# Chunks used by two graph layers at once: 2x2 blocks with seven products instead of eight

### Which function is being tuned?

```python
x = layernorm(x + (adj @ x) @ W0)
a = adj + eye(n); deg = a.sum(axis=1); dinv = where(deg > 0, deg ** -0.5, 0)
x = layernorm(x + ((dinv[:, None] * a * dinv[None, :]) @ x) @ W1)
```

### What does the change do?

A chunk used by both layers is taken as a 2x2 block matrix (two row halves of 512 by two tiles of 128 neighbours) times a 2x2 block of features (two tiles by two halves of 32 features). Two such chunks make a batch. Each layer's eight quarter products per chunk become seven, in the manner of Strassen and Winograd: VectorE forms four sums of the chunk's quarters in place (`sum_quads`) and four of the features (`mix`), and folds the seven sums of products once per block (`combine`). Every other use is also made of quarter products (stationary 128 x 32, PSUM quarter `2 * a + h`). The plan is new: all kept uses of a block stand ahead of its first batch, with other uses around them. SLOTS is 17 instead of 19; the loads remain 340 of 1 MB.

```diff
-SLOTS = 19
+BATCH = 2
+SLOTS = 17
+T_BUFFERS = 3
+FIRST_FILL = 7
+SECOND_FILL = 3
+LAST_FILL = 5
+QUARTER = 32
+ONE, KEPT, AGAIN, TURN = 3, 4, 5, 6
+D_BANK, E_BANK = (7, 1), (0, 2)
+P1, P2, P4 = (0, 2), (1, 3), ((2, 3), (0, 1))
+P3, P5, P6, P7 = (1, 3), (3, 1), (0, 2), (2, 0)
...
     for b in range(blocks):
+        fill = fill_of(b)
+        if b:
+            fill_with(take(fill, FIRST_FILL))
+            if b > 1:
+                for c in chunks(b - 1):
+                    step("use", 2, KEPT, b - 2, c)
+                end(2, KEPT, b - 2, False)
+                fill_with(take(fill, SECOND_FILL))
+            for c in chunks(b - 1):
+                step("use", 2, KEPT, b - 1, c)
+        batches = b * per_block // BATCH
+        left = sum(use[0] == "use" for use in fill) - (LAST_FILL if b == last else 0)
+        for n in range(batches):
+            step("direct", b, n)
+            if n:
+                step("sums", b, n - 1)
+            fill_with(take(fill, (n + 1) * left // batches - n * left // batches))
+        if batches:
+            step("sums", b, batches - 1)
+            steps.append(("combine", b))
+        fill_with(fill)
+        for j in (b + 1, b):
+            if j < blocks:
+                for c in chunks(j):
+                    step("use", 1, one_bank[b], b, c)
+        end(1, one_bank[b], b)
...
+            def use(layer, bank, s, c, first, last):
                 for k in range(CHUNK_TILES):
                     for a in range(2):
+                        for h in range(2):
+                            mm = product(bank, 2 * a + h,
+                                         yz[:, layer - 1, c * CHUNK_TILES + k, quarter(h)],
+                                         slots[:, s, k, COLS * a:COLS * a + COLS],
+                                         first and k == 0, last and k == CHUNK_TILES - 1)
                 return mm
+            def direct(i, n, slots_of, first, last):
+                for u, s in enumerate(slots_of):
+                    c = n * BATCH + u
+                    for layer in range(2):
+                        for k, where in enumerate((P1, P2)):
+                            product(D_BANK[layer], where[layer],
+                                    yz[:, layer, c * CHUNK_TILES + k, 0:QUARTER],
+                                    slots[:, s, k, 0:COLS], first and u == 0,
+                                    last and u == BATCH - 1)
+                pe.wait_ge(features_mixed, 4 * i + 4)
+                for layer in (1, 0):
+                    for u, s in enumerate(slots_of):
+                        mm = product(D_BANK[layer], P4[layer][u], mix_of(i, 3)[:, layer, u],
+                                     slots[:, s, 1, COLS:2 * COLS], first, last)
+                return mm
+            def sums(i, slots_of, first, last):
+                pe.wait_ge(quads_summed, 4 * i + 2)
+                for u, s in enumerate(slots_of):
+                    for layer in range(2):
+                        product(E_BANK[layer], P5[layer], mix_of(i, 0)[:, layer, u],
+                                slots[:, s, 1, COLS:2 * COLS], ...)
+                        product(E_BANK[layer], P7[layer], mix_of(i, 1)[:, layer, u],
+                                slots[:, s, 0, COLS:2 * COLS], ...)
+                pe.wait_ge(quads_summed, 4 * i + 4)
+                for u, s in enumerate(slots_of):
+                    tile = (batches[i][1] * BATCH + u) * CHUNK_TILES
+                    for layer in range(2):
+                        product(E_BANK[layer], P6[layer], mix_of(i, 2)[:, layer, u],
+                                slots[:, s, 0, 0:COLS], ...)
+                        mm = product(E_BANK[layer], P3[layer],
+                                     yz[:, layer, tile + 1, QUARTER:2 * QUARTER],
+                                     slots[:, s, 1, 0:COLS], ...)
+                return mm
...
+            def mix(i):
...
+                v.tensor_tensor(t1, f1, e1, ALU.subtract).then_inc(features_mixed, 1)
+                v.tensor_tensor(t3, f2, f1, ALU.subtract).then_inc(features_mixed, 1)
+                dve.wait_ge(features_mixed, 4 * i + 1)
+                v.tensor_tensor(t2, f2, t1, ALU.subtract).then_inc(features_mixed, 1)
+                dve.wait_ge(features_mixed, 4 * i + 3)
+                v.tensor_tensor(t4, e2, t2, ALU.subtract).then_inc(features_mixed, 1)
+            def sum_quads(i):
...
+                dve.wait_ge(chunk_used, direct_done[i])
+                v.tensor_tensor(a22, a21, a22, ALU.add).then_inc(quads_summed, 1)
+                v.tensor_tensor(a21, a11, a21, ALU.subtract).then_inc(quads_summed, 1)
+                dve.wait_ge(quads_summed, 4 * i + 2)
+                v.tensor_tensor(a11, a22, a11, ALU.subtract).then_inc(quads_summed, 1)
+                dve.wait_ge(quads_summed, 4 * i + 3)
+                v.tensor_tensor(a12, a12, a11, ALU.subtract).then_inc(quads_summed, 1)
+            def combine(b):
+                dve.wait_ge(firsts_copied, 4 * b)
+                folds = ((0, 0, D_BANK, P2), (1, 1, E_BANK, P6), (3, 1, E_BANK, P7),
+                         (2, 3, D_BANK, (P4[0][0], P4[1][0])), (1, 1, E_BANK, P5),
+                         (3, 3, E_BANK, P5), (2, 2, D_BANK, (P4[0][1], P4[1][1])),
+                         (1, 1, E_BANK, P3))
+                for nth, (to, of, bank, where) in enumerate(folds):
+                    for layer, into in enumerate((agg_sb, held[:, b % 2])):
...
+                        added = v.tensor_tensor(into[quarter(to)], into[quarter(of)],
+                                                banks_ps[quarter(where[layer]), bank[layer], :],
+                                                ALU.add)
...
+                if step[0] == "direct":
+                    if n_direct + 1 < len(batches):
+                        mix(n_direct + 1)
+                    sum_quads(n_direct)
```

More of the change, by code:

```diff
@@ L58, with fill_of @@
 GROUP = 2
[L61 to L68, removed]
-def make_plan(blocks, per_block):
-    steps, turning = [], []
-    uses_left = {}
+QUARTER = 32
+BANKS = 8
+ONE, KEPT, AGAIN, TURN = 3, 4, 5, 6
+D_BANK, E_BANK = (7, 1), (0, 2)
+P1, P2, P4 = (0, 2), (1, 3), ((2, 3), (0, 1))
+P3, P5, P6, P7 = (1, 3), (3, 1), (0, 2), (2, 0)
+def make_plan(blocks, per_block):
+    steps, turning, wait_uses = [], [], []
+    one_bank = [AGAIN if b in (1, 3) else ONE for b in range(blocks)]
+    last = blocks - 1
+    def fill_of(b):
+        mine = [("use", 1, one_bank[b], b, c) for j in range(b + 2, blocks) for c in chunks(j)]
+        if b == 4:
+            return mine + again(0, (2, 3), AGAIN)
+        if b == 5:
+            others = again(1, (3, 4), AGAIN)
+            return others[:per_block] + mine + others[per_block:]
+        if b == 6:
+            return again(0, (4,), AGAIN) + again(2, (4, 5), ONE)
+        if b == 7:
+            return again(0, (5,), AGAIN) + again(1, (5, 6), ONE) + again(3, (5, 6), AGAIN)[:-1]
+        return mine
     def chunks(j):
@@ L84, in turn, with end @@
     def turn():
+        wait_uses.clear()
         if turning:
             steps.append(("turn", *turning.pop()))
-    def end(layer, b, final):
+    def end(layer, bank, b, final=False):
         turn()
-        steps.append(("end", layer, b, final))
+        steps.append(("end", layer, bank, b, final))
         turning.append((layer, b, final))
[L92 to L111, removed]
-    for b in range(blocks):
[L115 to L141, removed]
+        wait_uses.append(TURN_LAG)
+    def step(*what):
+        if wait_uses:
+            wait_uses[0] -= 1
+            if wait_uses[0] < 0:
+                turn()
+        steps.append(what)
@@ new lines, in fill_with, with again, take @@
+    def fill_with(uses):
+        for use in uses:
+            if use[0] == "end":
+                end(*use[1:])
+            else:
+                step(*use)
+    def again(t, js, bank, final=False):
+        return [*(("use", 2, bank, t, c) for j in js for c in chunks(j)),
+                ("end", 2, bank, t, final)]
+    def take(fill, n):
+        taken = []
+        while fill and (n or fill[0][0] == "end"):
+            n -= fill[0][0] == "use"
+            taken.append(fill.pop(0))
+        return taken
@@ new lines, in make_plan @@
+    fill_with(again(0, (last - 1,), E_BANK[0])[:-1])
+    fill_with(again(2, (last - 1,), E_BANK[1])[:-1])
+    for b in (last - 1, last):
+        for c in chunks(last):
+            step("use", 2, KEPT, b, c)
+        end(2, KEPT, b, True)
+        if b < last:
+            fill_with(again(0, (last,), E_BANK[0], True))
+    fill_with(again(3, (last,), AGAIN, True))
+    fill_with(again(2, (last,), E_BANK[1], True))
+    fill_with(again(5, (last,), D_BANK[1], True))
+    fill_with(again(1, (last,), ONE, True))
@@ L142, in make_plan, with chunks_of, has_batches, place_loads @@
+    fill_with(again(4, (last - 1, last), E_BANK[0], True))
     turn()
     return steps
-def place_loads(uses):
```

(257 more changed lines are left out.)

50 lines of the change are left out of this document (9 added, 41 removed).

### Where does the old version spend its time?

One profiled execution on the slowest core, in us unless ns is written; L12 is line 12 of the kernel. 1 busy time (PEld: TensorE's weight loads), 2 busy tenths in 40 slices (PEclk: granted clock), 3 DMA queues, 4 the chain that ended last, 5 costly groups with the idle time before them and its releaser, 6 DMA issues.

```text
span 963.0 us, 9695 instructions
## 1 busy us (share of the span) xinstructions
PE 937.9 (97%) x4376; PEld 326.2 (34%) x4376; DVE 116.5 (12%) x321; ACT 42.0 (4%) x97; POOL 0.2 (0%) x4
## 2 busy tenths in 40 slices
PE   7997989999999999999999999999999999999996
PEld 4441323333333333333333333333333333333332
DVE  2100200200020002000200003000003000012443
ACT  2100000000000000000000000000000000000211
POOL 0000000000000000000000000000000000000000
PEclk9999999999999999999999999999999999999998
DMA  9999999999989988995899986999996999989994
GB/s 349 421 421 422 421 421 421 421 421 422 421 337 424 422 316 315 423 415 214 308 424 353 423 364 248 423 382 413 410 340 249 404 395 351 339 320 418 421 422 183
DMA packets 50873, 361.58 MB, mean 375 GB/s; under 512 B 5648, under 2 KB 5776, under 8 KB 7312
## 3 DMA queue, kind: packets, MB, share of 16 engines
q1 hardware_dynamic: 49680, 358.86, 92.8%
q10 hardware_dynamic: 1152, 2.10, 0.6%
HBM read 358.84 MB, written 2.10 MB: 375 GB/s over the span
## 4 chain that ended last, share of the span: by engine, by line
PE 87%; DMA 12%; DVE 1%; issue 0%; ACT 0%; DVEq 0%
PE banks_ps L372 82%; DMA slots<-adj_chunks 11%; PE banks_ps L360 3%; PE banks_ps L391 1%; PE banks_ps L385 1%; DMA work<-params 0%; DVE work L565 0%; DVE work L557 0%; DVE g L581 0%; ACT agg_sb L446 0%; PE banks_ps L339 0%; PE banks_ps L345 0%; DVE work L504 0%; DVE work L500 0%; DVE sums L576 0%
## 5 line engine op out<-in xcount | busy, mean ns | idle before, releaser
L372 PE MATMUL banks_ps<-slots,y 128*64 128x512 f32 x2048 | 468.2, 594 | 12.3 <-DMA slots<-adj_chunks 10.9
L372 PE MATMUL banks_ps<-slots,z 128*64 128x512 f32 x2048 | 463.3, 593 | 0.0
L372 PEld LDWEIGHTS banks_ps<-slots,y 128*64 128x64 f32 x2048 | 146.2, 137 | 302.3 <-issue 269.3
L372 PEld LDWEIGHTS banks_ps<-slots,z 128*64 128x64 f32 x2048 | 146.3, 137 | 288.7 <-issue 288.6
L557 DVE TENSOR_TENSOR work<-banks_ps,dinv 128x256 f32<-128x256 f32 x36 | 15.2, 423 | 485.8 <-PE banks_ps L385 485.5
L446 ACT COPY agg_sb<-banks_ps 128x512 f32<-128x512 f32 x26 | 15.2, 586 | 777.8 <-PE banks_ps L372 764.1
L526 DVE TENSOR_TENSOR g<-banks_ps,g 128x512 f32<-128x512 f32 x8 | 5.5, 692 | 324.3 <-PE banks_ps L391 324.3
L360 PE MATMUL banks_ps<-work,slots 128*128 128x384 f32 x64 | 24.9, 552 | 0.8 <-DVE from_agg L506 0.8
L360 PEld LDWEIGHTS banks_ps<-work,slots 128*128 128x128 f32 x64 | 13.0, 213 | 12.3 <-issue 3.6
L391 PEld LDWEIGHTS banks_ps<-from_agg,agg_sb 64*128 64x128 f32 x128 | 12.1, 187 | 6.5 <-issue 6.5
L391 PE MATMUL banks_ps<-from_agg,agg_sb 64*128 64x128 f32 x128 | 13.7, 285 | 0.0
(11 more groups left out here) (48 smaller groups left out, 76.8 us busy)
## 6 DMA issues: line engine op xcount, KB each, us to landing
slots<-adj_chunks SPq DMA_DIRECT2D x340, 1024.0 KB, 11.0
slots<-xT_halves SPq DMA_DIRECT2D x4, 512.0 KB, 7.0
out<-g ACTq DMA_DIRECT2D x8, 256.0 KB, 7.2
work<-params SPq DMA_DIRECT2D x1, 224.0 KB, 2.5
```

Source lines behind the costliest of these rows:

```text
L372: mm = pe.matmul(banks_ps[half(a), 2 * pair + layer - 1, :], stationary[:, c * CHUNK_TILES + k, :], slots[:, s, k, COLS * a:COLS * a + COL ...
```

### How fast was the old version?

| | |
|---|---|
| time, median of 3 runs | 964.8 us |
| profiled execution: time / span | 964.78 / 963.0 us |
| TensorE (PE) busy | 937.9 us, 97% |
| VectorE (DVE) busy | 116.5 us, 12% |
| ScalarE (ACT) busy | 42.0 us, 4% |
| DMA | 361.58 MB, 375 GB/s over the span, 340 chunk loads |
| chain that ended last | PE 87%, DMA 12%, DVE 1% |
| granted TensorE clock | 0.997 |

### What did the forecast say?

The prediction took the kernel to be bound by TensorE after its first blocks, which the loads pace. Its sum was 965 - 48 + 5 + 8 = 930 us, taken as 927 because loads may hide part of the delays; range 908 to 965.

### Faster or slower?

Change in run time: -3.5%.

The changed kernel takes 930.5 us (median of 4 runs, 930.07 to 930.97) against 964.2 us before: a ratio of 0.965, 95% interval 0.963 to 0.967, so 33.8 us less. The profiled execution has a span of 928.8 us instead of 963.0, at a granted clock of 0.997 in both.

A forecast was written before the change was run, and what follows sets the result against it.

The forecast's parts named there:

- 224 quarter products fewer: On TensorE, 112 chunks used by both layers: seven quarter products per layer instead of eight, 0.2145 us each, 48 us less.
- Four column groups run as two did: On TensorE: four column groups run side by side as two do now, so a quarter product costs 0.2145 us.
- its way to a slower kernel (1,745 us): TensorE's queue keeps only two column groups going, a quarter product costs 0.429 us, total about 1,745 us; slower: chance 0.25.
- About 5 us fall in blocks 1 and 2, which the loads pace: In blocks 1 and 2, paced by the loads, about 5 us of TensorE's saving of 48 us do not arrive.
- VectorE paces the late blocks a little: In the late blocks VectorE needs about 6.4 us a batch, TensorE 6.0 us plus few fills, costing 8 us.
- the 8 us: Time added over 56 batches for VectorE's pace in the late blocks, including waits at reversals of the column order.
- the cost that the forecast allowed for reversing the column order: Waits on TensorE where the column order reverses, included in the 8 us over 56 batches, with no size of their own.
- folding hides behind eight uses (13.7 us): Once per block, folding the products takes some 11 us and hides behind eight uses of TensorE, 13.7 us.
- 3 us for delays that the loads might hide: Taken off the sum of 930 us, giving 927, as loads may hide part of the added delays.

### Why was the prediction right, and where its steps were not?

**The main cause: 224 quarter products fewer, at an unchanged price.** The forecast was that TensorE, busy without gaps behind the first blocks, would lose 224 products of 0.2145 us, 48 us. It lost 2,048 - 1,936 = 112 rounds of 0.429 us, 48.0 us (a round is the group of matmul records that start together, two before and four after), and with one product more per layer and chunk in the changed kernel (a repeat of one of the seven), all else as it is, the time rose by 47.1 us, from 930.5 to 977.6. The granted clock was 0.997 before and after the change. This step held.

**Four column groups run as two did.** The forecast took it from matmuls of 64 columns, two side by side, that four of 32 columns would run at the same pace; its way to a slower kernel (1,745 us) was that they don't. They do: the kernel before with each matmul cut into two of 32 columns took 964.7 us against 964.5, with four weight loads every 0.43 us. The Trainium skill, "TensorEngine Tiling (Array Packing)", under Tiling Modes, lists 128x32 as four tiles and says that tiles work independently; the trace agrees, with four weight loads and four records every 0.43 us.

**"About 5 us fall in blocks 1 and 2, which the loads pace": right in size, wrong in cause.** The time lost in the first 195 us did rise by 5.5 us, from 16.3 to 21.8. But with one product more per layer and chunk it was still 20.2 us, and 20.5 us with the new order of uses and eight plain products. So the missing products account for 1.3 to 1.6 us, about the eight products of block 1 (8 x 0.2145 = 1.7 us); behind 195 us, still in block 2, no load is waited for any more, and block 2's 16 products count in full. Of the other 4 us some 3 belong to the new plan with its 17 slots, as the kernel before cut into quarter products, in its old order, lost 17.4 us there (one profiled execution each). Whether the two slots or the order cost them was not tried. That 5 us came out is luck.

**A term that was not in the sum: the plan itself costs.** The forecast put the new order of uses and the 17 slots at nothing. With eight plain products in the new order, and no work for VectorE on them, the kernel took 969.4 us, 4.9 us more than before. Against the kernel before in quarter products the profiled span is 4.6 us longer: 3.2 us of waits for loads (20.5 against 17.4 up to 195 us), and 1.4 us for two more transposes of finished layer-2 sums.

**"VectorE paces the late blocks a little": wrong.** The forecast gave VectorE 6.4 us a batch (two chunks, 28 quarter products) against TensorE's 6.0, and lost 8 us by it. Its own rows give less: four operations of 1.23 us and, on the same line through 692 ns for 512 elements and 423 for 256, four of 0.29 us are 6.1 us. Nor are the 8 us worked out: 0.4 us over 56 batches would be 22. The timeline of VectorE in block 6, where a batch has hardly any other use beside it (start, length, operation, idle before):

```profile
658.03 1.22 DVE L692 TENSOR_TENSOR slots<-slots 128x1024 f32<-128x1024 f32 x1 [0.20 <-PE banks_ps L422]
659.17 1.22 DVE L693 TENSOR_TENSOR slots<-slots 128x1024 f32<-128x1024 f32 x1
660.42 1.23 DVE L695 TENSOR_TENSOR slots<-slots 128x1024 f32<-128x1024 f32 x1
661.68 1.23 DVE L697 TENSOR_TENSOR slots<-slots 128x1024 f32<-128x1024 f32 x1
662.83 0.28 DVE L678 TENSOR_TENSOR mixes<-yz 128x128 f32<-128x128 f32 x1
663.03 0.28 DVE L679 TENSOR_TENSOR mixes<-yz 128x128 f32<-128x128 f32 x1
663.23 0.29 DVE L681 TENSOR_TENSOR mixes<-yz,mixes 128x128 f32<-128x128 f32 x1
663.55 0.29 DVE L683 TENSOR_TENSOR mixes<-yz,mixes 128x128 f32<-128x128 f32 x1
664.04 1.23 DVE L692 TENSOR_TENSOR slots<-slots 128x1024 f32<-128x1024 f32 x1 [0.19 <-PE banks_ps L422]
```

The length of the large operations was forecast well, 1.23 us. The Trainium skill, "VectorE: DVE Perf Modes", section "The TRN2 errata — SBUF-src ops pay a fixed extra latency per instruction", gives (N + 151) / 0.96 ns for a float32 `tensor_tensor` addition; for 1,024 elements that is an estimate of 1,224 ns, and the trace agrees with 1,223. But operations overlap a little: of the small ones, two start 0.20 us behind the one before, at 0.28 us of length. From one batch's first operation to the next one's it is 6.01 us, and 0.19 us of that is a wait for TensorE; so a batch needs 6.01 - 0.19 = 5.8 us, under TensorE's 6.0, and VectorE is the one that waits. It is close: 0.2 us a batch. The chain of waits of the changed kernel has TensorE running through all of block 6 behind its first batch (start, us, what, records):

```profile
608.41 1.24 DVE slots L697
...
609.69 70.59 PE banks_ps L422 x656
```

656 / 4 = 164 rounds of 0.429 us are 70.4 of these 70.6 us. The same row shows that the cost that the forecast allowed for reversing the column order, which happens twice a batch, is not there either.

**Where the 8 us were.** The forecast had 8 us lost to VectorE's pace. About that much was lost to VectorE, which is luck, as it went at two other places and by latency: TensorE waits there for a single chain of operations to end, while VectorE has time to spare (it was busy for 83 of the 116 us from 510 to 626). First, in the first batch of blocks 3 to 7 nothing but the next batch's products and half of its own sums, 4.3 us, stands between the products that free the chunk and the sums that need all four of VectorE's operations, 4.9 us and the hand-over: 0.87 us each, 4.4 in all. Second, the step "folding hides behind eight uses (13.7 us)" failed in blocks 4 to 6. The chain of the changed kernel through block 4's fold:

```profile
440.89 0.60 PE banks_ps L486 x4
441.57 0.57 ACT agg_sb L581
...
443.98 0.69 DVE agg_sb L710
...
455.44 0.44 DVE work L757
...
457.28 0.70 DVE agg_sb L804
457.99 0.04 issue
458.03 1.71 PE banks_ps L492 x16
```

The fold alone was forecast well: from 443.98 to 455.44 it takes 11.5 us. But it starts only when the transpose of another row block's sum, which stands one use behind the last of the seven products, has read the shared `agg_sb` (440.89); ScalarE's four copies, 2.4 us, come ahead of it, and that other block's rows, 1.8 us, and the last addition, 0.7 us, behind it. TensorE has ten uses (one chunk by one layer, 1.72 us each) beside this chain, the eight and two of those that follow them: one ahead of the other block's transpose (L486) and nine, 36 rounds of four records, between it and the transposes that need the fold (L492). The timeline (start, length, operation, idle before):

```profile
440.82 0.66 PE L486 MATMUL banks_ps<-work,agg_sb 128*128 128x128 f32 x4
441.41 15.66 PE L422 MATMUL banks_ps<-slots,yz 128*32 128x512 f32 x144
458.03 1.71 PE L492 MATMUL banks_ps<-from_agg,agg_sb 64*128 64x128 f32 x16 [0.97 <-DVE agg_sb L804]
```

Behind 441.41 the chain still takes 16.6 us, and the nine uses only 15.4. TensorE waited about 1 us in each of the three blocks. With single other uses moved to earlier batches, both waits vanished and the time fell by 7.1 us, to 923.4.

**The sum.** The runs split the change into three steps: the new plan with the old arithmetic took the kernel from 964.5 us, its median beside these runs, to 969.4 (+4.9), VectorE's work from there to 977.6 (+8.2), and the eighth product left out to 930.5 (-47.1). These are differences between one run and the next, so that they add up proves nothing; what each is worth is what they show. The forecast added 13 us to TensorE's saving of 48.0, 5 for the loads and 8 for VectorE. Measured are 14.0: 0.9 of the saving that did not arrive, 4.9 for the plan and 8.2 for VectorE. So its sum, 930, is close with two wrong steps in it and one term missing. It then took off 3 us for delays that the loads might hide, down to 927. For VectorE's waits nothing was hidden: taking them away gave back 7.1 us of the 7.2 that the records show.

### What carries over to other kernels?

Saving products on a saturated TensorE was worth nearly its full price here, 47.1 of 48.0 us. That asks for an engine with the throughput to form the sums, and for enough other work in front of each dependent stage; check the first and the last batch of every block, as the steady ones tell nothing about them. A large share of the chain of waits on another engine can stand for a few microseconds lost: read the idle time at the join, then move one piece of independent work in front of it. Price a new order of work by itself, with the old arithmetic in it; here it cost 4.9 us that the arithmetic had to earn first.

### What did the runs show of the hardware?

Float32 matmuls of 32 columns in four column groups kept the pace of one record of 512 columns every 0.429 us in each group, with twice the instructions and weight loads, and in either order of the groups. An addition over 32 partitions x 512 took 686 ns, over 128 x 512 it took 692: the fold's sixteen quarter additions cost sixteen full ones. VectorE's 56 batches of reading and writing in SBUF showed no effect on TensorE's rounds (70.6 us for 164 of them beside it) or on the rate of the loads: in a stretch of 23.2 us in which VectorE was busy for 22.4 us, the loads ran at 420 GB/s, against 421 where they set the pace before (window, length, busy us and count of PE, PEld, DVE, ACT and POOL, clock, DMA share, GB/s):

```profile
301.90:325.10 23.20, 23.20 (x220) 7.02 (x216) 22.40 (x33) 0.00 (x0) 0.00 (x0) 1.00 1.01 420
```
